# Half of the first and all of the second normalization's blocks transposed by DMA, rows and first weights in one queue

### What does this kernel compute?

```python
def layernorm(x): m = x.mean(-1); v = x.var(-1); return (x - m) / sqrt(v + 1e-5)

def attn(x):                   
    q, k, v = x @ Wq, x @ Wk, x @ Wv          # split into 16 heads
    s = (q @ k.T) * tril(ones)                # masked scores become 0, not -inf
    return (softmax(s / sqrt(T)) @ v) @ Wo

def quant(x):  s = 127 / clip(max|x|, 1e-5);  return clip(round(x * s), -128, 127) / s

def ffn(x):
    x1, x3 = split(quant(x) @ w13.T)
    g = relu(x1)**2 * x3
    return quant(rmsnorm(g) * norm_w) @ w2.T

x = x + attn(layernorm(x))
x = x + ffn(layernorm(x))
```

### What was edited?

Row blocks 8 to 15 of LN1 and all eight blocks of LN2 are no longer transposed by TensorE and copied by VectorE: SyncE issues one transposing DMA per block, from `xhat` (or `xq`) straight into `lnx` (or `xqfm`). The LN1 rows leave SyncE's queue for GpSimd's, where they stand in one order with the first weights, and they have eight buffers in place of three. The constants are loaded after the third `xhat`.

```diff
+NPE = 8
-    xin = [place(f"xin{i}", (68 + 8 * i) * KIB, D, F32) for i in range(3)]
+    xin = [place(f"xin{i}", o * KIB, D, F32)
+           for i, o in enumerate((68, 76, 84, 132, 140, 176, 184, 194))]
...
     def sync_program(sy):
-        for e in range(4):
-            sy.dma_start(xin[0][:, e * 512:e * 512 + 512], xt_d[0:128, e * 512:e * 512 + 512]
-                         ).then_inc(d_x0[e], 16)
-        for b in range(1, NB):
-            if b >= 3:
-                sy.wait_ge(a_xh, b - 2)
-            if b == 4:
-                sy.dma_start(identf[:], id_d[:]).then_inc(d_const, 16)
...
-            sy.dma_start(xin[b % 3][:], xt_d[b * 128:(b + 1) * 128, :]).then_inc(d_x[b % 3], 16)
+        sy.wait_ge(a_xh, 3)
+        sy.dma_start(identf[:], id_d[:]).then_inc(d_const, 16)
...
+        for b in range(NPE, NB):
+            sy.wait_ge(a_xh, b + 1)
+            sy.dma_start_transpose(lnx3[:, :, b * 128:b * 128 + 128], xhat[b % 2][:]
+                                   ).then_inc(d_t1[b % 2], 16)
...
+        def transpose2(tc):
+            sy.wait_ge(v_xqr, tc + 1)
+            sy.dma_start_transpose(xq3[:, :, tc * 128:tc * 128 + 128], xq[tc % 2][:]
+                                   ).then_inc(d_t2[tc % 2], 16)
+
         for tc in range(NQB):
+            if tc >= 1:
+                transpose2(tc - 1)
             sy.wait_ge(v_wo, 4 * tc + 4)
             sy.dma_start(x1sp_d[tc * 128:(tc + 1) * 128, :], x1s[tc % 3][:]).then_inc(d_sp[tc % 3], 16)
...
+        transpose2(NQB - 1)
...
     def gpsimd_program(g):
-        g.dma_start(identb[:], id_d[:]).then_inc(d_constb, 16)
-        for q in range(4):
-            g.dma_start(wv[:, q * 2048:(q + 1) * 2048],
...
+        def load_x(b):
+            if b >= 8:
+                g.wait_ge(a_xh, b - 7)
+            g.dma_start(xin[b % 8][:], xt_d[b * 128:(b + 1) * 128, :]).then_inc(d_x[b % 8], 16)
+        def load_wv0(q):
             g.dma_start(wv[:, q * 2048:(q + 1) * 2048],
                         wv_d[0][:, q * 2048:(q + 1) * 2048]).then_inc(d_wv0[q], 16)
+        for e in range(4):
+            g.dma_start(xin[0][:, e * 512:e * 512 + 512], xt_d[0:128, e * 512:e * 512 + 512]
+                        ).then_inc(d_x0[e], 16)
+        g.dma_start(identb[:], id_d[:]).then_inc(d_constb, 16)
+        load_x(1)
+        for q in range(3):
+            load_wv0(q)
+        load_x(2)
+        load_wv0(3)
+        load_x(3)
+        load_x(4)
         g.dma_start(wqk[0][:], wqk_d[0]).then_inc(d_wqk[0], 16)
+        for b in range(5, NB):
+            load_x(b)
...
-        g.wait_ge(p_t2, 2 * NQB)
+        for i in range(2):
+            g.wait_ge(d_t2[i], 8 * NQB)
         g.dma_start(slab[2][:], w13_d[2]).then_inc(d_w13[2], 16)
...
     def tensor_program(t):
+                elif b < NPE:
+                    t.wait_ge(v_ev, 2 * b + 2)
                 else:
-                    t.wait_ge(v_ev, 2 * b + 2)
+                    t.wait_ge(d_t1[b % 2], 16 * ((b - NPE) // 2 + 1))
...
-            if b + 1 < NB:
+            if b + 1 < NPE:
                 transposes1(b + 1)
...
-            if 1 <= tc < NQB - 1:
-                transposes2(tc - 1)
...
-            t.wait_ge(v_xq, NQB if hf == 0 else 2 * NQB)
+            for i in range(2):
+                t.wait_ge(d_t2[i], 4 * NQB * (1 + hf))
...
-                    if ti == 0 and x == 0 and c == 7:
-                        transposes2(NQB - 2)
-                    if ti == 1 and x == 1 and c == 7:
-                        transposes2(NQB - 1)
...
     def scalar_program(s):
-                if b >= 2:
+                if 2 <= b < NPE + 2:
                     s.wait_ge(p_t, 2 * b - 2)
-                s.activation(xhat[b % 2][:], xin[b % 3][:], AF.Identity, bias=nmr[b % 2],
+                elif b >= 2:
+                    s.wait_ge(d_t1[b % 2], 16 * ((b - 2 - NPE) // 2 + 1))
+                s.activation(xhat[b % 2][:], xin[b % 8][:], AF.Identity, bias=nmr[b % 2],
                              scale=rstd[b % 2]).then_inc(a_xh, 1)
```

More of the change, by code:

```diff
@@ L244, in build_program @@
     d_constb = sem("d_constb")
-    d_x = [sem(f"d_x{i}") for i in range(3)]
+    d_x = [sem(f"d_x{i}") for i in range(8)]
     d_wv0 = [sem(f"d_wv0{i}") for i in range(4)]
@@ L248, in build_program @@
     d_x0 = [sem(f"d_x0{i}") for i in range(4)]
+    d_t1 = [sem(f"d_t1{i}") for i in range(2)]
+    d_t2 = [sem(f"d_t2{i}") for i in range(2)]
     d_wqk = [sem(f"d_wqk{i}") for i in range(2)]
@@ L288, in build_program @@
     v_xqr = sem("v_xqr")
-    v_xq = sem("v_xq")
     v_u = sem("v_u")
@@ L303, in build_program @@
     p_wo = sem("p_wo")
-    p_t2 = sem("p_t2")
     p_f = sem("p_f")
@@ L336, in sync_program @@
     def sync_program(sy):
-        for e in range(4):
-            sy.dma_start(xin[0][:, e * 512:e * 512 + 512], xt_d[0:128, e * 512:e * 512 + 512]
-                         ).then_inc(d_x0[e], 16)
-        for b in range(1, NB):
-            if b >= 3:
-                sy.wait_ge(a_xh, b - 2)
-            if b == 4:
-                sy.dma_start(identf[:], id_d[:]).then_inc(d_const, 16)
-                sy.dma_start(masks[:], mask_d[:]).then_inc(d_const, 16)
-                sy.dma_start(nw[:], nw_d[:]).then_inc(d_const, 16)
-            sy.dma_start(xin[b % 3][:], xt_d[b * 128:(b + 1) * 128, :]).then_inc(d_x[b % 3], 16)
+        lnx3 = lnx[:].rearrange("p (c w) -> p c w", w=T)
+        xq3 = xqfm[:].rearrange("p (c w) -> p c w", w=TQ)
+        sy.wait_ge(a_xh, 3)
+        sy.dma_start(identf[:], id_d[:]).then_inc(d_const, 16)
+        sy.dma_start(masks[:], mask_d[:]).then_inc(d_const, 16)
+        sy.dma_start(nw[:], nw_d[:]).then_inc(d_const, 16)
+        for b in range(NPE, NB):
+            sy.wait_ge(a_xh, b + 1)
+            sy.dma_start_transpose(lnx3[:, :, b * 128:b * 128 + 128], xhat[b % 2][:]
+                                   ).then_inc(d_t1[b % 2], 16)
         sy.wait_ge(p_pj, last_index("K", H - 1) + 1)
@@ L460, in gpsimd_program @@
                 el = (t - 40) // 4
-                g.wait_ge(v_xq, 2 * NQB)
                 for i in range(3):
@@ L511, in project @@
                 t.wait_ge(d_wqk[a % 2], 16 * (a // 2 + 1))
-                if a == 0:
-                    t.wait_ge(v_ev, 8 * b + 8)
                 w0 = D if kind == "K" else 0
@@ L634, in tensor_program @@
                 ins.then_inc(p_pv, 1)
[L636 to L648, removed]
         def output(n, c0, c1):
@@ L699, in tensor_program @@
             elif ti < 4:
-                t.wait_ge(v_xq, 2 * NQB)
+                t.wait_ge(v_pvu, 2 * H)
             else:
@@ L884, in vector_program @@
             else:
-                v.wait_ge(d_x[b % 3], 16 * (b // 3 + (b % 3 > 0)))
-                moments(xin[b % 3], b % 2, lambda e: None).then_inc(v_stat, 1)
-            if b >= 1:
+                v.wait_ge(d_x[b % 8], 16 * (b // 8 + (b % 8 > 0)))
+                moments(xin[b % 8], b % 2, lambda e: None).then_inc(v_stat, 1)
+            if 1 <= b <= NPE:
                 evac_t1(b - 1)
@@ L890, in vector_program @@
             shift_scale(b % 2).then_inc(v_rs, 1)
-        evac_t1(NB - 1)
         v.wait_ge(d_const, 48)
@@ L988, in vector_program @@
         head_out(H - 1, 1)
[L990 to L996, removed]
         def row_scale(tc):
@@ L1008, in round_row @@
             if tc >= 2:
-                v.wait_ge(p_t2, 2 * tc - 2)
+                v.wait_ge(d_t2[tc % 2], 16 * (tc // 2))
             v.tensor_scalar(xq[tc % 2][:], yb[:], MAGIC, MAGIC, op0=ADD, op1=SUB).then_inc(v_xqr, 1)
@@ L1029, in vector_program @@
             shift_scale(tc % 2).then_inc(v_rs2, 1)
-            if tc >= 1:
-                evac_t2(tc - 1)
         row_scale(NQB - 1)
@@ L1115, in vector_program @@
         gate(0)
-        evac_t2(NQB - 1)
         for ti in range(1, NT - 4):
```

### Where does the old version spend its time?

How to read it: one execution, slowest core, us unless ns; L and a number is a source line. 1 busy time by engine, 2 the same in 40 slices (tenths; PEclk the granted TensorE clock), 3 DMA queues, 4 the chain that set the end, 5 groups by cost and what they waited for, 6 DMA issues and landing times.

```text
span 1882.6 us, 25547 instructions; the slowest of 8 cores (1850.2 to 1882.6 us)
## 1 busy us (share of the span) xinstructions
PE 1795.2 (95%) x8756; PEld 828.0 (44%) x8756; DVE 849.9 (45%) x1365; ACT 411.2 (22%) x596; POOL 280.0 (15%) x324
## 2 busy tenths in 40 slices
PE   3999999999999999959999999999999998999999
PEld 2444444444444444424444444444444443444444
DVE  4542455555555567757742222222222249581011
ACT  2442233333333334413321111111111110000000
POOL 0001111111112122210012222222222211000000
PEclk9788899999999999989999999999999999999999
DMA  9523111311221135094344344365443417569321
GB/s 224 161 79 57 23 23 23 68 23 23 38 52 23 23 62 87 10 187 153 130 91 86 71 75 82 69 119 99 78 79 70 88 23 145 113 136 165 98 90 45
DMA packets 27483, 154.98 MB, mean 82 GB/s; under 512 B 3296, under 2 KB 3552, under 8 KB 12768
## 3 DMA queue, kind: packets, MB, share of 16 engines
q0 software_dynamic: 12672, 102.80, 31.6%
q1 hardware_dynamic: 14688, 50.56, 7.7%
HBM read 239.36 MB, written 16.78 MB: 136 GB/s over the span
## 4 chain that ended last, share of the span: by engine, by line
PE 89%; DMA 5%; ACT 2%; DVE 2%; issue 1%; DVEq 1%; POOL 0%; SPq 0%; ACTq 0%; POOLq 0%
PE PS L708 32%; PE PS L516 18%; PE PS L741 15%; PE PS L505 12%; PE PS L661 5%; PE PS L630 3%; DMA xin<-xt 2%; DMA wo<-wo 2%; PE PS L603 2%; PE PS L605 1%; DMA w2s<-w 1%; PE PS L569 1%; PE PS L646 0%; ACT kf L765 0%; ACT eb L802 0%
## 5 line engine op out<-in xcount | busy, mean ns | idle before, releaser
L708 PE MATMUL PS<-xqfm,slab 128*128 128x512 bf16 x2816 | 608.6, 379 | 0.0
L708 PEld LDWEIGHTS PS<-xqfm,slab 128*128 128x128 bf16 x2816 | 275.4, 98 | 331.9 <-issue 0.7
L516 PE MATMUL PS<-lnx,wqk 128*128 128x512 bf16 x1536 | 365.3, 388 | 7.1 <-ACT kf L765 5.6
L741 PE MATMUL PS<-w2s,arena 128*128 128x512 bf16 x1408 | 307.4, 381 | 6.8 <-DMA w2s<-w 6.6
L505 PE MATMUL PS<-wv_sb,lnx 128*128 128x512 bf16 x1024 | 249.1, 396 | 4.8 <-ACT vt L763 4.8
L1044 DVE TENSOR_TENSOR ut<-PS,rt 128x512 f32<-128x512 f32 x88 | 60.9, 692 | 409.6 <-PE PS L708 409.6
L516 PEld LDWEIGHTS PS<-lnx,wqk 128*128 128x128 bf16 x1536 | 150.8, 99 | 189.3 <-issue 48.2
L741 PEld LDWEIGHTS PS<-w2s,arena 128*128 128x128 bf16 x1408 | 138.4, 98 | 175.5 <-issue 11.8
L454 POOL TENSOR_TENSOR sqacc<-sqacc,sq 128x512 f32<-128x512 f32 x86 | 108.7, 1264 | 464.6 <-ACT sq L824 464.6
L802 ACT ACTIVATE eb<-PS 128x1024 bf16<-128x1024 f32 (+1 forms) x192 | 153.5, 806 | 31.4 <-DVE PS L954 17.6
L831 ACT ACTIVATE rt<-PS 128x512 f32<-128x512 f32 x88 | 52.5, 597 | 493.3 <-PE PS L708 493.3
(11 more groups left out here) (112 smaller groups left out, 1174.2 us busy)
## 6 DMA issues: line engine op xcount, KB each, us to landing
slab<-w POOLq DMA_DIRECT2D x44, 1024.0 KB, 9.2
w2s<-w POOLq DMA_DIRECT2D x16, 1408.0 KB, 20.8
wqk<-wqk POOLq DMA_DIRECT2D x16, 1024.0 KB, 9.4
xin<-xt SPq DMA_DIRECT2D x15, 1024.0 KB, 9.1
wo<-wo POOLq DMA_DIRECT2D x4, 2048.0 KB, 20.4
x1s<-xt SPq DMA_DIRECT2D x8, 1024.0 KB, 5.0
x1sp<-x1s SPq DMA_DIRECT2D x8, 1024.0 KB, 4.3
ot<-x1sp SPq DMA_DIRECT2D x32, 256.0 KB, 5.5
```

Source lines behind the costliest of these rows:

```text
L516: ins = t.matmul(bank(pb), wqk[a % 2][:, w0 + c * 128:w0 + c * 128 + 128], lnx[:, c * T + b * 512:c * T + b * 512 + 512], start=(c == 0), ...
L708: ins = t.matmul(bank(b0 + x), slab[fb % 4][:, x * D + c * 128:x * D + c * 128 + 128], xqfm[:, c * TQ + hf * 512:c * TQ + hf * 512 + 512], ...
L741: ins = t.matmul(bank(b), arena[:, f * TQ + hf * 512 + j * 128:f * TQ + hf * 512 + j * 128 + 128], w2s[slot][:, (f % 11) * 512:(f % 11) * ...
```

### How fast was the old version?

| what | value |
|---|---|
| time, median of 3 runs | 1868.09 us |
| the profiled execution: time, span of its slowest core | 1884.17 us, 1882.6 us |
| granted clock of that core, mean | 0.976 |
| TensorE matmuls busy, share of the span | 1795.2 us, 95% |
| VectorE, ScalarE, GpSimd busy | 849.9, 411.2, 280.0 us |
| 0 to 47 us: TensorE busy, DMA busy share, GB/s | 17.28 us, 0.93, 225 |
| 47 to 94 us: TensorE busy, DMA busy share, granted clock | 43.02 us, 0.56, 0.79 |
| 94 to 141 us: TensorE busy, DMA busy share, granted clock | 47.00 us, 0.26, 0.81 |
| 920 to 960 us (end of Wo): TensorE busy, granted clock | 40.00 us, 1.00 |

### What was predicted before the run?

Around both normalizations TensorE was taken as the bound, busy 95% of the span. 8 + 8.4 + 7.1 + 2.0 - 3 - 4 = 18.5 us off 1868.1 gave 1849.6, stated as 1851 us, between 1832 and 1892.

### What happened to the run time?

Run time went down by 0.62%.

The changed kernel takes 1856.43 us, where the kernel before takes 1868.06 us. The ratio is 0.9938, with a 95% interval from 0.9918 to 0.9957: faster by 11.6 us, or 0.6%. The forecast was 1851 us, within 1832 to 1892. In the profile of the kernel before, the slowest core (2) and core 3 had a granted clock of about 0.8 between 47 and 188 us, so stages are compared here on core 0 of either kernel: in the kernel before its clock was 0.72 between 50 and 60 us and 1.00 from 60 us on.

A forecast was written before the change was run, and what follows sets the result against it.

The forecast's parts named there:

- LN2 by DMA: Second normalization: eight transposed blocks leave TensorE, 7.1 us, with the 2.0 us wait for the last rounded row; 4 us off.
- rows and weights in one queue, eight buffers: Start of the first normalization: one ordered queue brings rows wanted next before later weights, saving an estimated 8 us.
- half of LN1 by DMA: First normalization: 8 of 16 transposed blocks leave TensorE, 8.4 us, less 3 us as transfers keep up or nearly so.
- The start of LN1: TensorE's opening gap, 33.6 us in four waits for xhat: the ordered queue was to save an estimated 8 us.
- 3 us given back: First normalization: taken off because eight transposing transfers of about 6 us keep up with the projection, or nearly so.
- The rival: First stage: transposing transfers of about 10 us, TensorE waits some 50 us more, about 1900 us; slower by over 2%: 0.15.
- The 4 us given back before tile 2 of the up projection: Second normalization: taken off because the last row's transfer comes just as tile 2 of the up projection wants it.

### Why was the prediction right in its range and wrong in one term?

The kernel became faster by 11.6 us, against 17 us forecast (18.5 us by the sum). The main cause of the gain is that LN2's eight transposes left TensorE (6.7 us) and that the rows, in one queue and with eight buffers, reach LN1 earlier (7.5 us); the main cause of its being small is that the first transposing transfer of LN1 ran beside the row loads, took 14.6 us where 4.2 us is the rule, and made TensorE wait 8.0 us. By kernels with one part each:

| part | forecast | measured |
|---|---|---|
| LN2 by DMA | 7.1 + 2.0 - 4 = 5.1 us | 1867.8 - 1861.1 = 6.7 us |
| rows and weights in one queue, eight buffers | 8 us | 1861.1 - 1853.6 = 7.5 us |
| half of LN1 by DMA | 8.4 - 3 = 5.4 us | 1853.6 - 1856.4 = -2.8 us |

The three terms of the measured column add up by the way they are made, here to 11.4 us, as the kernel before took 1867.8 us beside these kernels. The intervals of the ratios are 0.0013 to 0.002, or 2.4 to 3.7 us, to either side, and a difference of two kernels is known no better; the sign of the last term rests on times that do not overlap (1853.1 to 1854.2 against 1855.8 to 1857.0 us) and on the traces. Two terms are near the forecast. The third has the wrong sign: it is 8.2 us off, where the whole sum is 6.9 us off.

**The start of LN1.** The forecast took 8 us of the 33.6 us that TensorE waited for `xhat`, and not more, because the same bytes must still come through transfer engines that are nearly full. The size held: on core 0 the first K tile starts at 50.31 us and not at 57.19 us. Two readings behind it did not. The forecast put most of the 33.6 us down to a row load of 15.33 us; the wait behind that load was 6.1 us, and 19.0 us lay before the first block. And it named only the order of the queue. A kernel with eight buffers but no common order shows that the buffers have a part: the first K tile starts at 54.8 us in the mean of four cores, against 57.7 us with three buffers and 50.3 us with both, and the first scores come at 123.5 us against 129.5 and 120.3 us. Which of the two does more is left open.

**Half of LN1 by DMA: the step that failed.** The forecast read that the transposing transfer takes "about 6 us" and that eight of them "keep up" with the projection, "or nearly so", for 3 us given back. It had the warning before it, 512 KB of weights that took 20.3 us to land among other traffic, but did not price the first transfer beside the loads. Alone the transfer is faster than 6 us, 4.2 us, and once the loads were through the blocks did keep up, with waits of 1.26 and 1.30 us. But the transfers begin while the loads of the last rows and the weights behind them still fill the transfer engines: the DMA share was 1.02 between 70 and 80 us and 1.01 between 80 and 90 us, and 0.98 between 80 and 90 us in the kernel before, so that this could be read ahead. The first one took 14.57 us. What was given back was not 3 us but 10.6 us of waits, 8.0 us of it for the first block that the DMA transposed, and some 2.8 us more in slow matmuls behind that: an estimated 13.4 us, which outweigh the 8.4 us of transposes that left TensorE. Over the wait and behind it the granted clock was 0.65 between 80 and 90 us and 0.84 between 90 and 100 us, that is, partly at the lower level of 1.2 GHz: 13 matmuls of block 8 took 5.01 us, or 385 ns each, where 16 take 3.62 us, or 226 ns each, at a granted clock of 1.00, the level of 2.4 GHz. Two runs show that the loads are the cause. With twelve blocks on TensorE and the DMA's four after the loads, every transfer lands in 4.2 to 4.3 us, and the kernel takes 1850.9 us, 2.7 us less than with all 16 on TensorE. With the last four row loads held until block 8's transfer has landed, that one lands within 5.9 us, and block 10's, issued behind the held loads, takes 21.1 us and makes TensorE wait 18.19 us.

The trace has a reason to offer, which no run isolates: a transposing transfer of 512 KB is made of 2080 packets under 512 B, while the row loads move in large ones. The Trainium skill, on its page DMA: Bandwidth & Descriptors, section Queues, rings and completion order, says that a DMA engine takes turns between its queues packet by packet. By that rule, if what the profile counts as packets is what the page calls so, a stream of small packets gets a small share of the bytes whenever a load is in flight; 14.6 and 21.1 us beside loads against 4.2 us without agree with it. Where the time goes is shown only in part: of the 14.57 us, 10.96 us passed while SyncE was still issuing the transfer, against 1.7 to 3.3 us for the others.

**The rival.** The strongest way to a slower kernel was a transfer of 10 us for every block, one after the other. It did not come about: seven of the eight landed within 4.2 to 5.3 us, and behind block 8 TensorE waited 1.3 us twice.

**LN2 by DMA.** The terms were near. The eight transposes left TensorE: Wo with LN2 fell from 135.4 to 128.5 us on core 0. The 4 us given back before tile 2 of the up projection came as a wait of 2.7 us for the last row's transfer, and behind it 16 matmuls that took 5.18 us, about 1.7 us over the 3.45 us that 16 need at full clock. On core 0 that is about 4.4 us in all, near the forecast. Wo, LN2 and the up projection together became 4.3 us shorter there, against 5.1 us forecast; that the time of the kernel with LN2 alone fell by 6.7 us, being that of the slowest of eight cores, is not explained by this core.

### What carries over to other kernels?

Price a transposing DMA twice: once alone, and once beside the loads that will be in flight when it is issued; here it was 4.2 us against 14.6 to 21.1 us. Read from the DMA share over time which loads a new transfer will meet: a small transfer on the critical path should start after the burst has drained (here from block 12 on, not 8), or the earlier work should stay on the engine that had it. And the waits of 8.0 and 2.7 us on TensorE cost their length here and then 2.8 and 1.7 us in slow matmuls, so add both to the sum.

### What did the runs show of the hardware that was not expected?

- The transposing transfer of 512 KB lands in 4.2 us without other traffic, about the time in which a plain store of 1 MB from SBUF to DRAM lands (4.5 us in the changed kernel). While one was under way (99 to 101.4 us on core 0) the transfer engines were full and moved 212 GB/s; full of row loads (60 to 70 us) they moved 338 GB/s. The Trainium skill, on its page Advanced Engine Details and Errata, section X-Bar Transpose (TRN2), says that transposing transfers are as fast as regular ones; from issue to landing, at this size, the trace shows about half the bytes in the same time, and under two thirds of the rate, so that it differs from the page.
- Waits of 8.0 and 2.7 us on TensorE were each followed by a stretch in which the granted clock was partly at the lower level (0.65 and 0.84 in the two stretches of 10 us around the first, 0.91 between 920 and 940 us around the second). The 16 matmuls behind them took about 2.8 us (block 8's 16 matmuls from 87.88 to 94.12 us, against 3.45 us) and 1.7 us longer.
- The cores' spans lay closer together with the changed rows: 1850.4 to 1854.2 us in the profiled execution, against 1851.5 to 1866.5 us in a run of the kernel before that took 1868.1 us. As the slowest core is what counts, a part of the gain may be this. With LN2 alone the spread stayed (1851.5 to 1860.3 us), and so it did with eight buffers but no common order (1845.4 to 1854.9 us); with the queue and all of LN1 on TensorE it was 1845.7 to 1851.9 us. That points to the order of the queue; why the cores differ without it was not tried.
